# One pixel-weighting step moved to ScalarE, packing by f16 additions, the unpaired tap row as 64x64 products, and another order of all engines

**Trace summary.** One profiled execution on the slowest core, in us unless ns is written; L12 is line 12 of the kernel. 1 busy time (PEld: TensorE's weight loads), 2 busy tenths in 40 slices (PEclk: granted clock), 3 DMA queues, 4 the chain that ended last, 5 costly groups with the idle time before them and its releaser, 6 DMA issues. The chain is left out here.

```text
span 555.1 us, 10536 instructions
## 1 busy us (share of the span) xinstructions
PE 428.6 (77%) x4320; PEld 252.9 (46%) x4320; DVE 462.4 (83%) x423; ACT 298.3 (54%) x358; POOL 210.3 (38%) x77
## 2 busy tenths in 40 slices
PE   0448889898798959898789879896789869886440
PEld 0324455545464625565355544554455635543210
DVE  1645697999899995999699986999699978989745
ACT  4123657666466645666466636666466637373330
POOL 5000000336352724254433635254234535263753
PEclk9968999989899997999898978999899989897765
DMA  8988889777999889887989799877989767641344
GB/s 228 207 174 190 175 160 215 131 171 153 203 225 212 192 176 251 173 176 144 224 189 221 169 197 229 193 160 149 225 199 212 151 155 156 154 95 23 94 116 116
DMA packets 26832, 96.85 MB, mean 174 GB/s; under 512 B 8616, under 2 KB 9008, under 8 KB 26784
## 3 DMA queue, kind: packets, MB, share of 16 engines
q1 hardware_dynamic: 26784, 96.18, 78.6%
HBM read 27.82 MB, written 25.69 MB: 96 GB/s over the span
## 5 line engine op out<-in xcount | busy, mean ns | idle before, releaser
L775 PE MATMUL cv<-planes,wl 128*64 128x385 f16 (+1 forms) x2304 | 224.5, 350 | 57.9 <-DMA planes<-planes 32.3
L775 PEld LDWEIGHTS cv<-planes,wl 128*64 128x64 f16 x2304 | 151.1, 115 | 118.1 <-issue 36.5
L372 POOL TENSOR_TENSOR res<-res,xin 128x1568 f32<-128x1568 f32 x31 | 110.2, 3555 | 220.6 <-DVE res L711 220.6
L633 DVE SCALAR_TENSOR_TENSOR xin<-cv,scale,xin 128x784 f32<-128x784 f32 x96 | 96.7, 1025 | 51.6 <-PE cv L786 51.1
L362 POOL TENSOR_TENSOR half<-band 128x784 f32<-128x784 f32 x32 | 92.8, 2921 | 114.7 <-ACT band L418 114.7
L408 ACT ACTIVATE qb<-cv 128x784 f16<-128x784 f32 x96 | 77.3, 819 | 74.0 <-PE cv L775 73.7
L644 DVE SCALAR_TENSOR_TENSOR xin<-qb,bscale,xin 128x1568 f32<-128x1568 f16 x48 | 100.0, 2084 | 0.0
L711 DVE SCALAR_TENSOR_TENSOR res<-half,obias 128x784 f32<-128x784 f32 x64 | 76.9, 1226 | 5.2 <-DMA out<-res 5.1
L418 ACT ACTIVATE band<-lb,bias,inv 128x784 f32<-128x784 f32 x64 | 62.6, 1003 | 16.1 <-PE lb L896 15.3
L455 ACT ACTIVATE neg<-xin,nkbias 128x1568 f32<-128x1568 f32 x32 | 51.3, 1602 | 30.8 <-DVE xin L655 18.9
L655 DVE SCALAR_TENSOR_TENSOR xin<-neg,calpha,xin 128x1568 f32<-128x1568 f32 x32 | 58.9, 1841 | 3.6 <-ACT neg L455 3.6
(11 more groups left out here) (77 smaller groups left out, 255.3 us busy)
## 6 DMA issues: line engine op xcount, KB each, us to landing
out<-res SPq DMA_DIRECT2D x64, 392.0 KB, 4.8
xin<-in_x SPq DMA_DIRECT2D x30, 784.0 KB, 9.9
planes<-pk SPq DMA_DIRECT2D x64, 217.0 KB, 5.4
planes<-planes SPq DMA_DIRECT2D x32, 434.0 KB, 6.5
planes<-pk SPq DMA_DIRECT2D x128, 54.1 KB, 3.9
planes<-planes SPq DMA_DIRECT2D x32, 106.6 KB, 2.7
planes<-planes SPq DMA_DIRECT2D x32, 102.7 KB, 2.7
xin<-in_x SPq DMA_DIRECT2D x4, 392.0 KB, 6.1
```

Of the source, the lines that this page charges most:

```text
L372: nc.gpsimd.tensor_tensor(res[:, im, :], res[:, im, :], xin[:, l % SLOTS, im, :], ALU.add) \
L633: nc.vector.scalar_tensor_tensor(out=duo_rows(p, j).rearrange("p (a b) -> p a b", b=TN), in0=cv[:, t:t + 2, 0:TN], scalar=scale[:, v:v + 1 ...
L775: one = nc.tensor.matmul(cv[f * C:(f + 1) * C, t, 0:TN].rearrange("p (r w) -> p r w", w=W)[:, :, a:b], wl[:, v, k, :], pl[:, row:row + TR, ...
```

**Starting point.**

| | before |
|---|---|
| time, median of 3 runs (lowest to highest) | 559.42 us (558.93 to 563.57) |
| the profiled execution: its own time; its span | 556.87 us; 555.1 us |
| busy: PE, VectorE (DVE), ScalarE (ACT), GpSimd (POOL) | 428.6, 462.4, 298.3, 210.3 us |
| DMA: moved; packets' time as a share of 16 engines | 96.85 MB; 78.6% |
| mean granted TensorE clock | 0.917 |
| one pass of ScalarE over 1568 elements (`signs`) | 1.60 us |

**Computes.**

```python
s = conv3x3(sign(x + bias0), scale0 * sign(w0))
s = s + conv3x3(shift4(sign(x + bias0), 1), scale1 * sign(w1))
s = s + conv3x3(shift4(sign(x + bias0), 3), scale2 * sign(w2))   # shift4: quarters of the channels rolled down, up, right, left
z = prelu(batchnorm(s) + x + bias1) + bias2

ll, lh, hl, hh = haar_dwt(z)                                     # 28x28 each
fused = relu(bn(conv1x1(concat(ll, lh, hl, hh))))
sp = sigmoid(conv7x7(concat(mean_c(fused), max_c(fused))))       # one number per pixel
spatial_out = sp * fused
ch = sigmoid(mlp(mean_hw(spatial_out)) + mlp(max_hw(spatial_out)))
ll, lh, hl, hh = split(relu(bn(conv1x1(ch * spatial_out))))
out = haar_idwt(ll, lh, hl, hh) + z
```

**Modification.** Pixels are weighted by their spatial map on ScalarE, in 14 passes of 112x64, instead of one VectorE operation. ScalarE multiplies image 1's signs by `PACK` ahead of the packing, which is then a plain addition in f16, and both wrapped edges of a row are one operation; packing runs two pairs ahead. In the convolution, each tile's 3x3 taps were six products over 128 partitions, three of which had zeros in half of the weights. Those three are now over 64 partitions, tile 0 on the upper and tile 1 on the lower. VectorE's and GpSimd's `first_stage` take the half as an argument, and the last addition of the identity is on GpSimd.

```diff
 STEPS = VAR * DUOS
 PASSES = 6
-CENTRE_FIRST = (1, 0, 2, 3, 5, 4)
+UPPER_ROWS = (1, 0, 2)
+LAST_ROW = (3, 5, 4)
...
         sgn = sb("sgn", [P, 2, HP], F16)
-        pk = sb("pk", [P, 2, HH * RS], F16)
+        pkbuf = sb("pkbuf", [P, 2, HH * RS + 2], F16)
+        pk = pkbuf[:, :, 1:HH * RS + 1]
...
+        def edges(ap, step):
+
+            part, rows, cols = ap.ap
+            return bass.AP(ap.tensor, ap.offset, [part, rows, [step, 2], cols])
...
                 pp = pair % 2
-                sp.wait_ge(s_pk, 3 * pair + 3)
+                sp.wait_ge(s_pk, 2 * pair + 2)
...
-            def first_stage(l, k):
+            def first_stage(l, j, k):
 
                 if k == 0:
-                    pool.wait_ge(s_band, 4 * l + 2)
+                    pool.wait_ge(s_band, 4 * l + 2 + 2 * j)
                     if l:
                         pool.wait_ge(s_fly, 4 * l)
                 rows = "p i (r w) -> p i r w"
-                to = half[:, :, 0, :].rearrange("p i (r a w) -> p i r a w", a=2, w=W2)[:, :, :, k, :]
-                nc.gpsimd.tensor_tensor(to, band[:, :, 0, :].rearrange(rows, w=W2),
-                                        band[:, :, 1, :].rearrange(rows, w=W2),
-                                        (ALU.add, ALU.subtract)[k]).then_inc(s_halfP, 1)
+                to = half[:, :, j, :].rearrange("p i (r a w) -> p i r a w", a=2, w=W2)[:, :, :, k, :]
+                nc.gpsimd.tensor_tensor(to, band[:, :, 2 * j, :].rearrange(rows, w=W2),
+                                        band[:, :, 2 * j + 1, :].rearrange(rows, w=W2),
+                                        (ALU.add, ALU.subtract)[k]).then_inc(s_half[j], 1)
 
...
                 else:
                     act.wait_ge(s_x[k], 32 * (pair // SLOTS) + 32)
                 if pair:
-                    act.wait_ge(s_pk, 3 * pair)
+                    act.wait_ge(s_pk, 2 * pair)
                 nc.scalar.activation(sgn[:, im, :], xin[:, k, im, :], ACT.Sign, bias=pr[:, BIAS0:BIAS0 + 1]) \
                   .then_inc(s_sgn, 1)
+
+            def weight_signs(pair):
+
+                if not live(pair):
+                    return
+                act.wait_ge(s_sgn, 3 * pair + 1)
+                nc.scalar.activation(sgn[:, 1, :], sgn[:, 1, :], ACT.Copy, scale=PACK).then_inc(s_sgn, 1)
 
...
+            def weight_pixels(m):
+
+                if not live(m):
+                    return
+                act.wait_ge(s_sig, m + 1)
+                act.wait_ge(s_sum, m + 1)
+                act.wait_ge(s_mx, m + 1)
+                v = spt[:, :, :].rearrange("p g (i c) -> p (g i) c", c=C)
+                for k in range(NI):
+                    one = nc.scalar.activation(v[:, k, :], v[:, k, :], ACT.Copy, scale=sig[:, k:k + 1])
+                one.then_inc(s_spt, 1)
...
-                dve.wait_ge(s_sgn, 2 * pair + 2)
+                dve.wait_ge(s_sgn, 3 * pair + 3)
                 dst = pk[:, pp, :].rearrange("p (r c) -> p r c", c=RS)
                 src = sgn[:, :, :].rearrange("p i (r w) -> p i r w", w=W)
-                for to, of, n in ((X0, 0, W), (0, W - HALO, HALO), (X0 + W, 0, HALO)):
-                    nc.vector.scalar_tensor_tensor(out=dst[:, :, to:to + n], in0=src[:, 1, :, of:of + n], scalar=PACK,
-                                                   in1=src[:, 0, :, of:of + n], op0=ALU.mult, op1=ALU.add).then_inc(s_pk, 1)
-
+                nc.vector.tensor_tensor(dst[:, :, X0:X0 + W], src[:, 1, :, :], src[:, 0, :, :], ALU.add).then_inc(s_pk, 1)
+
+            def pack_edges(pair):
+
+                if not live(pair):
+                    return
+                dst = pk[:, pair % 2, :].rearrange("p (r c) -> p r c", c=RS)
+                src = sgn[:, :, :].rearrange("p i (r w) -> p i r w", w=W)
+                nc.vector.tensor_tensor(edges(dst[:, :, 0:HALO], X0 + W), edges(src[:, 1, :, W - HALO:W], HALO - W),
+                                        edges(src[:, 0, :, W - HALO:W], HALO - W), ALU.add).then_inc(s_pk, 1)
 
             dve.wait_ge(s_pr, 16)
...
-            def weight_pixels(m):
-
-                if not live(m):
-                    return
-                dve.wait_ge(s_sig, m + 1)
-                dve.wait_ge(s_sum, m + 1)
-                dve.wait_ge(s_mx, m + 1)
-                v = spt[:, :, :].rearrange("p g (i c) -> p (g i) c", c=C)
-                nc.vector.tensor_tensor(v, v, sig[:, :].unsqueeze(2).to_broadcast([GP, NI, C]), ALU.mult).then_inc(s_spt, 1)
-
...
-                for t in (j % DUOS * 2, j % DUOS * 2 + 1):
-                    for k in CENTRE_FIRST:
+                pair_of_tiles = (j % DUOS * 2, j % DUOS * 2 + 1)
+
+                def tap(t, k, f, rows, down, start, stop):
+                    row = f * HH + t * TR + down
+                    dx = k % 3 - 1
+                    a, b = max(0, -dx), W - max(0, dx)
+                    return nc.tensor.matmul(cv[f * C:(f + 1) * C, t, 0:TN].rearrange("p (r w) -> p r w", w=W)[:, :, a:b],
+                                            wl[rows, v, k, :], pl[rows, row:row + TR, X0 + a + dx:X0 + b + dx],
+                                            start=start, stop=stop)
+
+                for t in pair_of_tiles:
+                    for k in UPPER_ROWS:
                         for f in range(2):
-                            row = f * HH + t * TR + (2 if k >= 3 else 0)
-                            dx = k % 3 - 1
-                            a, b = max(0, -dx), W - max(0, dx)
-                            one = nc.tensor.matmul(cv[f * C:(f + 1) * C, t, 0:TN].rearrange("p (r w) -> p r w", w=W)[:, :, a:b],
-                                                    wl[:, v, k, :], pl[:, row:row + TR, X0 + a + dx:X0 + b + dx],
-                                                    start=(k == CENTRE_FIRST[0]), stop=(k == CENTRE_FIRST[-1]))
+                            tap(t, k, f, slice(0, P), 0, k == UPPER_ROWS[0], False)
+                for k in LAST_ROW:
+                    for h, t in enumerate(pair_of_tiles):
+                        for f in range(2):
+                            one = tap(t, k, f, slice(h * C, (h + 1) * C), 2 - h, False, k == LAST_ROW[-1])
                 one.then_inc(s_conv, 1)
 
             def correct(p, j):
...
         rows = w.transpose(1, 2, 3, 0)
-        wtap[0, :, v], wtap[1, :, v, 0] = rows[:, 0::2], rows[:, 1]
```

More of the change, by code:

```diff
@@ L235, in load @@
                 k = pair % SLOTS
+                if pair == SLOTS - 1:
+                    sp.wait_ge(s_set, 6)
                 if pair >= SLOTS:
@@ L321, in _ @@
             load(1)
-            for p in range(PAIRS + 4):
+            column_shifts(0, 1)
+            column_shifts(0, 2)
+            row_shifts(0, 1)
+            row_shifts(0, 2)
+            upper(0, 1)
+            load(2)
+            upper(0, 2)
+            sp.dma_start(toep[:, :, :], band7).then_inc(s_toep, 16)
+            base_plane(1)
+            column_shifts(1, 1)
+            column_shifts(1, 2)
+            row_shifts(1, 1)
+            row_shifts(1, 2)
+            upper(1, 1)
@@ new lines, in _ @@
+            load(3)
+            upper(1, 2)
+            base_plane(2)
+            column_shifts(2, 1)
+            column_shifts(2, 2)
+            row_shifts(2, 1)
+            row_shifts(2, 2)
+            upper(2, 1)
+            load(4)
+            upper(2, 2)
+            base_plane(3)
+            column_shifts(3, 1)
+            column_shifts(3, 2)
+            row_shifts(3, 1)
+            row_shifts(3, 2)
+            upper(3, 1)
+            load(5)
+            upper(3, 2)
+            base_plane(4)
@@ new lines, in _ @@
+            base_plane(PAIRS - 1)
+            column_shifts(PAIRS - 1, 1)
+            column_shifts(PAIRS - 1, 2)
+            store(PAIRS - 5, 0)
+            row_shifts(PAIRS - 1, 1)
+            row_shifts(PAIRS - 1, 2)
+            store(PAIRS - 5, 1)
+            upper(PAIRS - 1, 1)
+            upper(PAIRS - 1, 2)
+            store(PAIRS - 4, 0)
+            store(PAIRS - 4, 1)
+            store(PAIRS - 3, 0)
+            store(PAIRS - 3, 1)
+            store(PAIRS - 2, 0)
+            store(PAIRS - 2, 1)
@@ L373, in add_identity @@
                   .then_inc(s_out[im], 1)
[L375 to L379, removed]
+            for p in range(0, PAIRS):
+                first_stage(p, 0, 0)
+                first_stage(p, 0, 1)
+                add_identity(p, 0)
+                add_identity(p, 1)
         @block.scalar
@@ L495, in _ @@
             act.wait_ge(s_pr, 16)
-            for p in range(-2, PAIRS + 3):
+            signs(0, 0)
+            signs(0, 1)
+            weight_signs(0)
+            act.wait_ge(s_w, 16)
+            nc.scalar.activation(wl[:, :, :, :].rearrange("p a b c -> p (a b c)"), wstage, ACT.Sign).then_inc(s_wl, 1)
+            act.wait_ge(s_set, 3)
+            nc.scalar.activation(tmp[:, 6:12], tmp[:, 0:6], ACT.Sqrt).then_inc(s_sqrt, 1)
+            quotients(0, 0)
+            quotients(0, 1)
+            signs(1, 0)
@@ new lines, in _ @@
```

(231 more changed lines are left out.)

152 lines of the change are left out of this document (103 added, 49 removed).

**Estimate beforehand.** The prediction took VectorE, busy 55.58 of 60 us, as the bound. From 559.4 us it took 29 for VectorE's cut work and 8 for returned waiting, and added 2 for the fill: 524 us, range 504 to 546.

**After the run.** The edit saved 2.8% of the run time.

| | before | after |
|---|---|---|
| time, median (lowest to highest) | 559.20 us (558.93 to 563.57, 4 runs) | 543.98 us (542.67 to 547.16, 4 runs) |
| the profiled execution: its own time; its span | 556.87; 555.1 us | 542.67; 540.5 us |
| first PReLU addition of pair 0; of pair 2; of pair 14; of pair 15 starts at | 55.5; 106.5; 472.1; 499.8 us | 59.3; 109.8; 454.9; 480.0 us |
| mean period, pairs 2 to 14 | 30.47 us | 28.75 us |
| from pair 15's first PReLU addition to the end | 55.3 us | 60.5 us |

The ratio is 0.9718, 95% interval 0.9654 to 0.9782: faster by 2.8%. Where the 14.6 us of span came from can be added up from the table: pairs 2 to 14 gave 20.5 us (12 x 1.71) and the last period 2.7 us more, the first pairs lost 3.4 us (109.8 against 106.5) and the end lost 5.2 us.

What follows compares the result with a forecast made beforehand.

Steps and rivals of the forecast that it cites:

- The work removed: VectorE's pixel weighting (1079 ns per pair) and part of its packing go: 1.8 us per pair.
- ScalarE's 14 passes and the pass over signs: Work added on ScalarE: some 3 to 4 us plus about 1.6 us per pair, from 18.6 to some 24 us.
- straight off the fullest engine: VectorE's saving of 1.8 us per pair shortens the loop in full, about 29 us over sixteen pairs.
- The waits for planes: TensorE waiting for shifted planes, 24.7 us in twelve pairs, taken as most of VectorE's idle time.
- The 8 us of waiting: Packing two pairs ahead starts plane transfers earlier and returns 8 us; the DMA engines' 26 us per pair allow little more.
- The products: Convolution on TensorE: two or three of twelve product slots per step go, saving 2.3 to 3.5 us per pair.
- The fill: Start of the kernel: the extra pass ahead of the first packing loses about 2 us.
- The strongest way to the other side: ScalarE's 14 passes delay quotients, adding 1 us per pair, to about 575 us; slower by over 1% had chance 0.09.

**Why the prediction was wrong.**

The forecast was 524 us, 35 us below the kernel before; the gain measured was 15 us. The direction was right, and 544 us lies in the stated range, but the gain was less than half of what was forecast.

**What is the main cause of the measured outcome?** Most of the gain came from the new order, and the work that was cut brought little, because the transfers that build the shifted planes bind the loop, in the kernel before in every second pair and in the changed one nearly throughout. With only the order changed and all operations as before the kernel took 548.3 us, beside 556.0 us for the kernel before and 545.9 us for the changed kernel in the same rounds: 7.8 us by the order and about 2.4 us by the cut work, a rough split, as the intervals overlap. That transfers bind was shown by storing only an eighth of the output, with no engine's work touched: the kernel before fell from 556.0 to 526.2 us and the changed one to 516.8 us.

The edge pass is the small addition of `pack_edges` (before, the last two operations of `pack`) that lets a pair's plane transfers start. Two pairs make a circle with two legs: from an edge pass to `conv(p, 2)` on its planes, and from that convolution to the edge pass of pair `p + 2`. On average over pairs 4 to 13 the legs took 26.0 and 35.0 us before, 27.2 and 31.4 us with only the order changed, 27.4 and 30.0 us in the changed kernel. So the new order did not shorten the way through the transfers; it brought the next edge pass closer behind the convolution. Which move within the order does it (the place of the edge pass, the order of the queue, the channel work one pair later) was not tried singly and stays open.

**The work removed was sized right.** The prediction took 1.8 us per pair off VectorE: 1.08 for the weighting of pixels, 0.75 for the packing. The traces show 1.08 and 0.80 ((34.4 - 21.6)/16), and VectorE's busy time per pair fell from 27.4 to 25.4 us in the steady stretch. It put ScalarE's 14 passes and the pass over signs at 4.6 to 5.6 us per pair; they take 3.46 and 1.50.

**The step that failed: "straight off the fullest engine".** The prediction took VectorE's busy share of 0.93 for a bound and charged each us saved there in full, 29 us in all. It had read the transfers' 0.86 x 30 = 26 us per pair and used them only to cap the waiting that returns. But those transfers stand in a chain, each waiting for the one before (edge pass, base plane, row shifts, upper copy, convolution), that took 27.4 us on average from pair 4 to 13, with the DMA engines 0.92 busy. With the pixel weighting put back on VectorE alone, the kernel took 544.1 us, within noise the same as without it, where this step priced it at 17 us. With the packing put back alone it took 543.9 us. With the stores cut to an eighth it took 516.8 us, and VectorE was busy 60.00 of 60 us. Where the transfers do not bind, the step is right: with such stores in both kernels the period falls from 28.1 to about 25.7 us in the later half of the loop. The Trainium skill bears on why a store's bytes delay a plane at all: "DMA: Bandwidth & Descriptors", section "Issuing engines are not separate DMA queues", says that transfers share the same 16 DMA engines and interleave there. The trace agrees: with the stores short, the base plane's landing fell from 10.8 to 7.2 us (median).

**A second part of that step: the average hid two kinds of pairs.** The waits for planes, 24.7 us, were taken as one sum over twelve pairs. They were seven waits of up to 5.3 us, and the pairs alternated between 28.0 us (VectorE full) and about 33 us (late planes). In the former VectorE's work counts in full, in the latter not at all. A list of the periods would have shown it.

**The 8 us of waiting that earlier packing was to give back.** TensorE's waits for planes did not shrink in the changed kernel, they grew from 24.7 to 30.0 us; with only the order changed they were 19.0 us. Only the large addition of the packing runs two pairs ahead. The edge pass, for which the transfers wait, now stands ahead of the first `add_b` of the pair in work instead of just behind it, and from its end to the pair's first convolution there are 17.4 us instead of 12.0. The base plane used up that head start: it landed 10.8 us after its issue instead of 5.4 (medians; 9.8 with only the order changed), and in the new queue a `load` (two issues of 784 KB) stands shortly ahead of it. What another place of `load` would give was not tried. That the order was worth 7.8 us, so near to the 8, is in part luck.

**The products.** The prediction counted twelve slots of products per step and expected two of them to go if weight loads bind, three if not: 2.3 to 3.5 us of TensorE per pair. A step went from 2.21 to 1.83 us at full clock, which is two slots and 2.3 us per pair; that weight loads are the reason is not shown. With all six products over 128 partitions again and the rest as changed, the kernel took 546.6 us instead of 544.0. That fits a path on which only one step of six lies between a landed plane and `channel_sums`.

**Fill and end.** The fill was priced at 2 us for the extra pass ahead of the first packing. That pass cost nothing: the first convolution started at 21.16 us after 21.05, as the shorter packing made up for it. But pair 0 still came 3.8 us late; 2.4 us of that were there when the convolution on its third plane started, at 48.59 us after 46.23, with the new queue order ahead of it. The end was not priced and lost 5.2 us: the last sigmoid map came 19.7 us after the last PReLU addition had started, where it had been 13.9 us. At the end `back` stands behind `fusion`, and the last `spatial` behind the projections of the pair before, which would explain it but was not tried. The 14 passes of ScalarE did not lose there: from that map to weighted pixels it took 3.7 us, where VectorE, held by another operation, had needed 5.1 us.

**The strongest way to the other side** was that ScalarE, with 24 us of work per pair in order, would hold up the loop, to about 575 us. ScalarE is busy 22.5 us per pair (187.51 x 28.75 / 240). Taking its 14 passes away left 544.1 us, and with short stores the loop ran at 25.7 us per pair with all of ScalarE's work in place, so it did not bind.

**What to carry to other kernels.**

List the periods of a loop one by one before pricing a cut: if they alternate, two limits take turns, and a cut on one of them is worth only its own pairs. If an engine and the transfers both stand near 0.9 busy, follow one buffer around (who releases the transfer, when it lands, what waits for it, what that releases) until the circle closes; a cut pays by its share of that circle and otherwise turns into waiting. The cheapest test is to shrink transfers that nothing downstream computes with, such as the stores (the output is then incomplete): if the loop speeds up, transfers held it, and a cut of an engine's work has to be priced behind them.

**What the runs showed of the hardware.**

**Waiting costs TensorE twice.** In the changed kernel a convolution step (24 products) takes 1.83 us. Where it had waited 2.39 us for its plane it took 3.30 us:

```profile
315.89 3.30 PE L1036 MATMUL cv<-planes,wl 128*64 128x392 f16 x24 [2.39 <-DMA planes<-planes]
```

The windows view (busy us of PE, PEld, DVE, ACT and POOL, then granted clock, DMA share, GB/s) gives a granted clock of 0.50, which is 1.2 GHz, in that step, and 1.00, 2.4 GHz, in the steps ahead of the wait and after:

```profile
305.70:307.50 1.80, 1.80 (x32) 1.11 (x32) 1.80 (x2) 1.80 (x3) 0.29 (x1) 1.00 0.52 63
313.50:315.90 2.40, 0.01 (x2) 0.01 (x2) 2.40 (x3) 2.37 (x11) 0.00 (x0) 0.97 0.55 118
315.90:319.10 3.20, 3.20 (x28) 1.60 (x32) 3.20 (x4) 1.43 (x6) 0.00 (x0) 0.50 0.98 227
323.10:324.90 1.80, 1.80 (x26) 0.88 (x26) 0.74 (x1) 0.94 (x3) 1.55 (x1) 1.00 1.04 210
```

The idle 2.4 us followed a stretch of small products. The same shape came at the starts at 286.25, 344.88, 373.89, 403.35 and 432.49 us; steps after waits of 2.73 us (at 136.77 us) and 2.14 us (at 183.34 us) took 1.83 us, so not each such wait does it. The 1.5 us stand between a late plane and the work that waits for it. With short stores, where no wait for a plane was over 1.8 us (from 110 to 470 us), the clock was 1.00 from 170 to 410 us, where it had been 0.92. The Trainium skill, "TensorE: Matmul & The Clock Gate", section "What's actually happening", says that the clock is throttled by default and that activity releases it; this trace agrees.

**GpSimd and VectorE slow each other.** The same identity addition on GpSimd takes 3555 ns on average before and 4510 ns after:

```profile
L432 POOL TENSOR_TENSOR res<-res,xin 128x1568 f32<-128x1568 f32 x32 | 144.3, 4510 | 163.4 <-DVE res L878 163.4
```

It is the order that does it, as the kernel with only the order changed shows 4508 ns. At the end of the changed kernel one of them, beside `second_stage` on VectorE, takes 4.21 us and the next, with VectorE idle, 3.48 us; the four VectorE operations beside the first take 7.10 us where a single one takes 1.03. The Trainium skill, "GPSIMD Engine Reference", section "Key points", names shared SBUF interfaces and contention with VectorE operations that have two SBUF inputs. `second_stage` is such an operation, so the trace agrees.

In the changed kernel as it is VectorE also waits (30.4 us for the channel sums), and what the slowing costs there was not tested. With short stores, where VectorE is full, it shows in the period. From pair 5 to 10 the packing addition started just behind a `first_stage` of GpSimd and took 2.62 us:

```profile
215.92 2.62 DVE L721 TENSOR_TENSOR pkbuf<-sgn 128x1568 f16<-128x1568 f16 x1
```

```profile
215.83 4.43 POOL L424 TENSOR_TENSOR half<-band 128x784 f32<-128x784 f32 x2 [1.48 <-ACT band L487]
```

After that it came ahead of `first_stage` and took 0.96 us, and the periods fell from 27.2 to about 25.7 us. So where VectorE is the bound, a start 0.1 us later on one engine can cost about 1.5 us per pair. No kernel with the two kept apart was run.
